# A recommendation tower on one core: ids spread with a full-height matmul, three tables ahead, and one product chunk fewer in plain fp32

## The diff under test

The spread's two operands get 128 rows in place of 13; the added rows of the ids are zeroed. Three tables' ids are spread ahead of the first selection in place of two, with one warm-up product after them in place of two. Two chunks in place of three are multiplied directly in fp32. The last gathers no longer wait for a batch of products.

```diff
-WARM_UP_PRODUCTS = 5, 2
+WARM_UP_PRODUCTS = 5, 1
+SPREAD_FIRST = 3
-DIRECT = 3
+DIRECT = 2
 def behind_pe(gather):
-    chunks = min(12 * gather // 5 - 12, CHUNK0[-1])
-    batches = (gather - GATHERS_IN_SELECTION) // 2 + 1
-    return chunks, batches
+    return min(12 * gather // 5 - 12, CHUNK0[-1])
...
-    order = [("keep_warm", WARM_UP_PRODUCTS[0])] + [("spread_ids", k) for k in range(AHEAD)]
+    order = [("keep_warm", WARM_UP_PRODUCTS[0])] + [("spread_ids", k) for k in range(SPREAD_FIRST)]
     order.append(("keep_warm", WARM_UP_PRODUCTS[1]))
     for k in range(SELECTED_COUNT):
...
-        if k == 1:
-            order.append(("spread_ids", AHEAD))
-        if 1 <= k < SELECTED_COUNT - AHEAD:
+        if SPREAD_FIRST <= k + AHEAD < SELECTED_COUNT:
             order.append(("spread_ids", k + AHEAD))
         order += [("select", k), ("rows", 1 if k >= ROWS_BEHIND else 0)]
...
-        ids_rows_r = sb("ids_rows_r", [SELECTED_COUNT, B], fp32r)
-        ones_at = sb("ones_at", [SELECTED_COUNT, SELECTED_COUNT], fp32r)
+        ids_rows_r = sb("ids_rows_r", [P, B], fp32r)
+        ones_at = sb("ones_at", [P, SELECTED_COUNT], fp32r)
...
-                    if batches > 0:
-                        pool.wait_ge(products_done, batches)
...
+            nc.vector.memset(ids_rows_r[:].bitcast(fp32), 0.0).then_inc(ids_rows_zeroed, 1)
             dve.wait_ge(identity_ready, 1)
-            nc.vector.tensor_copy(ones_at[:], identity[0:SELECTED_COUNT, 0:SELECTED_COUNT]).then_inc(ones_ready, 1)
+            nc.vector.tensor_copy(ones_at[:], identity[:, 0:SELECTED_COUNT]).then_inc(ones_ready, 1)
+            dve.wait_ge(ids_rows_zeroed, 1)
             dve.wait_ge(ids_rows_landed, 16)
-            nc.vector.tensor_copy(ids_rows_r[:], ids_rows[:]).then_inc(ids_rows_ready, 1)
+            nc.vector.tensor_copy(ids_rows_r[0:SELECTED_COUNT, :], ids_rows[:]).then_inc(ids_rows_ready, 1)
...
-                    nc.tensor.matmul(gram[:, n % SPREAD_BANKS, :], ones_at[:, n:n + 1].broadcast_to([SELECTED_COUNT, P]),
+                    nc.tensor.matmul(gram[:, n % SPREAD_BANKS, :], ones_at[:, n:n + 1].broadcast_to([P, P]),
                                      ids_rows_r[:], start=True, stop=True).then_inc(ids_spread, 1)
```

More of the change, by code:

```diff
@@ L28 @@
 GROUPS = -(-len(GATHERED) // GROUP)
-GATHERS_IN_SELECTION = 50
 SLOTS = 32
@@ L225, in build @@
         ids_rows_landed = sem("ids_rows_landed")
+        ids_rows_zeroed = sem("ids_rows_zeroed")
         ids_rows_ready = sem("ids_rows_ready")
@@ L369, in _ @@
                         pool.wait_ge(rows_turned, GROUPS * (t - 2) + s // GROUP + 1)
-                    chunks, batches = behind_pe(len(GATHERED) * t + s)
+                    chunks = behind_pe(len(GATHERED) * t + s)
                     if chunks > 0:
                         pool.wait_ge(chunk_selected, chunks)
-                    if batches > 0:
-                        pool.wait_ge(products_done, batches)
                     pool.indirect_dma_start(
```

## The computation

```python
e = jnp.stack([tbl_f[ids[:, f]] for f in range(26)], axis=1)       # 512 samples, 26 tables of 128 columns
T = jnp.concatenate([r_dense[:, None, :], e], axis=1)              # 512 x 27 x 128
Z = jnp.einsum('bnd,bmd->bnm', T, T)
z = Z[:, iu0, iu1]                                                 # the 351 pairs above the diagonal
h = jnp.concatenate([z, r_dense], axis=1)                          # 512 x 479
h = jnp.maximum(h @ W_top1 + b_top1, 0.0)                          # 512 wide
h = jnp.maximum(h @ W_top2 + b_top2, 0.0)                          # 256 wide
y = h @ W_top3
```

## Where the time went without the edit

| | |
|---|---|
| runs | 123.73, 123.86, 124.65 us |
| the profiled execution | 124.49 us, span 122.4 us |
| TensorE busy | 114.4 us, 93% of the span |
| VectorE busy | 90.0 us, 74% |
| ScalarE busy | 71.8 us, 59% |
| GpSimd busy | 60.7 us, 50% |
| granted clock as listed | 1.0 |

### Its profile

How to read it: one execution, slowest core, us unless ns; L and a number is a source line. 1 busy time by engine, 2 the same in 40 slices (tenths; PEclk the granted TensorE clock), 3 DMA queues, 4 the chain that set the end, 5 groups by cost and what they waited for, 6 DMA issues and landing times.

```text
span 122.4 us, 2692 instructions
## 1 busy us (share of the span) xinstructions
PE 114.4 (93%) x1013; PEld 92.0 (75%) x1013; DVE 90.0 (74%) x222; ACT 71.8 (59%) x136; POOL 60.7 (50%) x59
## 2 busy tenths in 40 slices
PE   4999969999999999999999998997896999979993
PEld 4745647777777878777788897996895999977980
DVE  2198089999389999999979983599869459981221
ACT  2570486595995674839384267779957436642221
POOL 2888767588878887888888878810000000000000
PEclk9999999999999999999999999999999999999999
DMA  3991998876727658567353512110000000000000
GB/s 70 307 236 43 259 245 202 245 192 164 216 67 228 200 106 236 149 160 213 56 206 87 171 43 67 36 36 0 3 5 0 5 0 5 0 0 6 0 0 0
DMA packets 5126, 13.05 MB, mean 107 GB/s; under 512 B 2005, under 2 KB 2132, under 8 KB 5114
## 3 DMA queue, kind: packets, MB, share of 16 engines
q1 hardware_dynamic: 3152, 9.10, 26.5%
q0 software_dynamic: 1664, 3.41, 10.9%
q10 hardware_dynamic: 298, 0.37, 1.0%
HBM read 12.88 MB, written 0.00 MB: 105 GB/s over the span
## 4 chain that ended last, share of the span: by engine, by line
PE 89%; issue 3%; ACT 3%; DVE 3%; POOL 0%; POOLq 0%; DVEq 0%; ACTq 0%
PE sums L620 22%; PE sums L622 20%; PE gram L665 11%; PE sums L705 5%; PE gram L600 4%; PE rowsT L643 4%; PE sums L617 4%; PE rowsT L593 3%; PE sums L681 3%; PE sums L710 2%; PE sums L631 2%; PE rowsT L727 2%; PE mlpT L727 2%; PE mlpT L693 2%; PE rowsT L732 1%
## 5 line engine op out<-in xcount | busy, mean ns | idle before, releaser
L375 POOL DMA_INDIRECT rows<-tbl,idx_sb x52 | 59.9, 1153 | 18.4 <-PE sums L622 9.1
L620 PE MATMUL sums<-onehot,table_h 125*128 125x512 f32 (+1 forms) x115 | 45.3, 397 | 1.0 <-DVE onehot L501 1.0
L501 DVE TENSOR_SCALAR onehot<-ids_rel 125x512 fp32r<-125x512 f32 x118 | 42.2, 426 | 2.7 <-ACT ids_rel L413 2.6
L622 PE MATMUL sums<-onehot,table_l 125*128 125x512 f32 (+1 forms) x115 | 43.5, 382 | 0.0
L620 PEld LDWEIGHTS sums<-onehot,table_h 125*128 125x128 f32 x115 | 21.6, 188 | 8.5 <-issue 2.1
L434 ACT COPY featT<-sums 128x512 f32<-128x512 f32 (+1 forms) x13 | 13.6, 1048 | 19.3 <-PE sums L622 19.3
L622 PEld LDWEIGHTS sums<-onehot,table_l 125*128 125x128 f32 x115 | 21.7, 188 | 4.0 <-issue 0.2
L493 DVE TENSOR_TENSOR table_l<-raw,table_h 125x1280 fp32r<-125x1280 f32 (+2 forms) x13 | 17.3, 1329 | 7.3 <-ACT table_h L405 7.3
L665 PE MATMUL gram<-featT 128*64 128x52 f32 x512 | 16.8, 222 | 0.6 <-ACT featT L434 0.6
L665 PEld LDWEIGHTS gram<-featT 128*64 128x64 f32 x512 | 15.7, 138 | 2.1 <-issue 1.0
L450 ACT COPY featT<-rowsT 128x512 f32<-128x512 f32 (+1 forms) x16 | 15.4, 963 | 1.7 <-PE rowsT L643 1.7
(11 more groups left out here) (66 smaller groups left out, 106.3 us busy)
## 6 DMA issues: line engine op xcount, KB each, us to landing
raw<-tbl SPq DMA_DIRECT2D x7, 560.0 KB
raw<-tbl SPq DMA_DIRECT2D x5, 448.0 KB
raw<-w SPq DMA_DIRECT2D x3, 512.0 KB
rows<-tbl,idx_sb POOLq DMA_INDIRECT x52, 3.8
raw<-tbl SPq DMA_DIRECT2D x7, 65.0 KB
raw<-tbl ACTq DMA_DIRECT2D x1, 280.0 KB
raw<-tbl SPq DMA_DIRECT2D x5, 52.0 KB
denseT<-dense_t SPq DMA_DIRECT2D x1, 256.0 KB, 5.4
```

Source lines behind the costliest of these rows:

```text
L375: pool.indirect_dma_start(rows[:, t % 2, s, :], None, tables[f], bass.IndirectOffsetOnAxis(ap=idx_sb[:, t, f:f + 1], axis=0)).then_inc(row ...
L501: nc.vector.tensor_scalar(onehot[0:SELECT_PARTS, n % ONEHOTS, :], ids_rel[0:SELECT_PARTS, k % IDS_BUFFERS, :], float(c), None, ALU.is_equa ...
L620: nc.tensor.matmul(dst, table_h[0:SELECT_PARTS, n % PART_BUFFERS, c, :], hot, start=(c == 0), stop=False)
L622: nc.tensor.matmul(dst, table_l[0:SELECT_PARTS, n % PART_BUFFERS, c, :], hot, start=False, stop=(c == PLACES[n] - 1)).then_inc(chunk_selec ...
```

## Expected

TensorE was taken to bound the kernel through the whole selection, with VectorE close behind. 123.9 us less 2.1 for the front and less 1.3 for the earlier clock gave 120.5 us, range 119.6 to 122.5 us.

## Measured

Run time went down by 3.5%.

The changed kernel takes 119.95 us (median of ten runs, 119.18 to 121.38), the kernel before 124.28 us (ten runs, 123.33 to 124.98). The ratio is 0.965, 95% interval 0.960 to 0.969: faster by 3.5%.

A forecast was written before the change was run, and what follows sets the result against it.

The forecast's parts named there:

- the shorter front: Ahead of 20 us: earlier third-table ids, a cheaper spread and one direct chunk fewer save about 2.1 us, restart losses included.
- third table's ids ahead: At the start: spreading these ids before the first table is done removes the chain of waits ending in TensorE's 1.03 us.
- one direct chunk fewer: At the start: replacing a direct chunk of about 0.9 us warm by a high and low pair of 0.46 gives 0.4 us.
- a clock that rises earlier: Full-height spreads bring full speed near 6.3 us, not 9.7; direct chunks take 1.6 us less, counted as 1.3; two in three.
- the spread's price: In the stream two spreads take 0.72 us for both; taking one out was claimed to save about 0.33 us there.
- What the change saves ahead of 20 us should reach the end nearly whole: TensorE, busy for all of 20 to 56 us, bounds the selection, so about 2.1 us saved earlier should last.
- the one-hot wait: Before the selection TensorE lacks a one-hot for 1.03 us, behind the third table's late ids and cast; claimed to go.
- the restart losses: Losses when TensorE restarts, included without a size of their own in the 2.1 us saved ahead of 20 us.
- two chances in three: The chance given to the early clock rise at the start; without it the forecast was 121.8 us.
- The gathers freed of the products: The gathers were claimed to stay off the path, since no row transpose waited for one; no saving counted.

## Afterwards

### Why the prediction was right in its number and wrong in its cause

The prediction was 120.5 us, made of 2.1 us for the shorter front (third table's ids ahead, one direct chunk fewer) and 1.3 us for a clock that rises earlier. The measured time is 119.95 us. That the number held is luck: the largest cause was not in the sum, and both terms of it were set too high.

**The main cause, not foreseen: a matmul of 13 rows holds TensorE up at every table.** With the padded spreads alone, earlier clock included, the kernel took 119.78 us against 124.01 us, the whole gain. With only the spreads of the stream put back to 13 rows the changed kernel took 121.46 us in place of 119.95; with all spreads of 13 rows it took 122.66, and padding those of the stream alone made that 120.20. So the stream's padding is worth 1.5 to 2.5 us of the gain. In the kernel before, such a spread (the matmul that brings a table's ids to all partitions) stands in ten places, mostly between transposes of 128 rows and products of 125. From the first transpose to the second product it takes 1.29 us, and 0.91 us once the spread has 128 rows: 0.38 us each, 3.8 us in all, of which other waits take back a part. The same distance was measured with other heights: 13, 32, 33 and 64 rows all cost it, 65, 96, 97, 125 and 128 cost nothing. The Trainium skill, on its page "TensorEngine Tiling (Array Packing)", section "Key Properties", says: "Mode switching requires drain: Changing tiling mode (not just tile) drains the TensorE"; its modes have 32, 64 or 128 rows. The trace agrees with a border at 64, and shows 0.38 us for going in and out again. That a matmul of few rows changes the mode by itself is inferred from this; neither page nor trace states it.

**The step that failed** is the spread's price. The prediction counted 0.33 us for a spread taken out of the stream, half of the 0.66 us that two take there, and nothing for the ten places whose spreads were padded. The trace of the kernel before had the evidence: behind each spread the next two products start at distances of 0.42 and 0.34 us, though products of the same 512 columns follow each other at 0.23 us.

**"What the change saves ahead of 20 us should reach the end nearly whole": right alone, wrong beside the padded rows.** Early ids, the chunk fewer and the freed gathers alone brought 1.35 us (122.66 against 124.01), not 2.1. All that they had saved by 18 us, 1.60 us in the trace, was still there at the last spread (1.58 us); it was the saving that was set too high. Of the 2.1 us, 1.03 for the one-hot wait, 0.33 for the spread and 0.4 for the chunk make 1.76, and the restart losses had to be 0.34; the trace has 1.18 us for wait and restart together, which is 0.15 of restart, and the chunk fewer gave nothing because the clock rose later. Added to the padded rows the three brought nothing (119.95 against 119.78). Once TensorE is further ahead it meets another limit: with everything changed it waits from 20 to 28 us for gathered rows, and the twelfth gather, issued at 19.6 us, lands 6.5 us later, as measured with the dense input's load moved four tables back. The absence of waits for gathers in the trace before was read as room; it said nothing of how close behind the gathers were.

**The earlier clock: seen, but not each time, and too large as a gain.** With two or three padded spreads at the start TensorE was at full speed by about 7 us in four of the five kernels profiled (with the padded rows alone the three direct chunks took 2.25 us in place of 4.35). In the fifth, which tried other heights in the stream, the same start was as slow as before, 4.07 us. With 13-row spreads at the start it was slow in all three. So the prediction's two chances in three were fair, and that the height is what moves the rise is not shown. With the padded stream and 13-row spreads at the start the kernel took 120.20 us: the first spreads are worth 0.25 us beside 119.95, and 0.8 us beside the changed kernel's executions without a fall of the clock, not 1.3. With a 13-row stream they are worth 1.2 us (122.66 against 121.46). The same second is only saved once, and the waits for gathered rows take the rest.

**The gathers freed of the products**: the prediction put them off the path. No kernel tried them alone, but the last gather starts at 80.94 us in the profiled execution after and at 79.01 before, and no transpose behind 30 us waits for one in either. With the dense input's load moved, one waits 0.56 us at 45.7 us.

### What to carry to other kernels

Read TensorE by the distance between starts, not by durations or busy share: a stop is hidden in overlapping records, and products that start 0.42 and 0.34 us behind their forerunners where others follow at 0.23 are the only sign of it. Where a matmul with few contraction rows stands among full ones, try padding it past 64 rows with zeros; here 485 ns of zeroing, off the path, bought some 4 us, an early rise of the clock included. When several savings aim at the same stage, try each alone: the largest may be all of the gain. And take a rise of the clock from more than one execution: here the same start had it early in one kernel and late in another.

### What the runs showed of the hardware that was not expected

- The stop depends on which side of 64 rows the height lies, and not on how many rows are missing: 33 and 13 rows cost the same, 65 and 128 the same.
- The moment at which TensorE's clock rises differs between kernels, and between two profiled executions of the same start. With two or three padded spreads from 3.8 us on, TensorE was at 2.4 GHz by about 7 us in four profiled executions (the instructions of a direct chunk last 592 or 593 ns in the median); in a fifth, and in the three with 13 rows, it was still at 1.2 GHz at 9 us (1,061 ns, in the fifth 1,057). The granted clock is listed as 1.00 for all these stretches, so only distances and durations tell it. The Trainium skill, on "TensorE: Matmul & The Clock Gate", section "What's actually happening", calls half speed the default and says that activity releases it. The traces agree that all start at half speed; whether the 13 rows delay the rise, or it falls out so by chance, five executions against three do not settle.
- The clock can fall again in the midst of the selection. In the profiled execution after, TensorE had waited 0.91 us near 20 us and 2.14 us near 26 to 28 us for gathered rows; from 29.3 us its products followed each other at 0.43 us in place of 0.23, and this time the records say so (the windows view of the changed kernel, columns as above):

```profile
29.00:31.00 2.00, 2.00 (x7) 1.51 (x6) 0.00 (x0) 2.00 (x4) 1.39 (x3) 0.54 0.46 104
31.00:33.00 2.00, 2.00 (x7) 1.62 (x6) 0.34 (x1) 1.56 (x2) 1.67 (x2) 0.61 0.24 70
33.00:34.00 1.00, 1.00 (x7) 0.78 (x6) 1.00 (x1) 0.00 (x0) 0.72 (x1) 1.00 0.23 66
```

Eight products at 0.43 us in place of 0.23 are 1.6 us. Of the changed kernel's thirteen executions five have a mean granted clock of 0.986 and spans of 118.3 to 120.3 us, the other eight one of 1.0 and 117.0 to 118.0 us. All fourteen listed executions of the kernel before stand at 1.0. So a wait of TensorE may cost more than its own length, but that the waits brought the fall on is not shown: with the dense input's load moved it waited 2.7 us for gathered rows, 1.8 of it at one place, and the clock stayed at 1.0.
